# The start of an eight-core attention and feed-forward kernel: unit order, an early transpose and the order of the loads

**Profiler page.** The page is one execution under the profiler, slowest core; times in us unless marked ns, Lnnn a source line. Parts: engine busy times, 40 slices in busy tenths (PEclk is TensorE's granted clock), DMA queues, the critical chain, the costliest instruction groups (busy, mean ns, idle before and its releaser), DMA issues.

```text
span 1413.6 us, 24345 instructions; the slowest of 8 cores (1409.4 to 1413.6 us)
## 1 busy us (share of the span) xinstructions
PE 1393.2 (99%) x7814; PEld 748.5 (53%) x7814; DVE 786.7 (56%) x1301; ACT 715.8 (51%) x1011; POOL 117.5 (8%) x133
## 2 busy tenths in 40 slices
PE   6999999999999999999999999999999999999999
PEld 3665744754664564474475466444444444444444
DVE  4795477568579859868976975775501001001111
ACT  4773699789767758757767766774300000000000
POOL 1100000000000000000000000000012111121232
PEclk9999999999999999999999999999999999999999
DMA  9945254454234434424425220049373643545354
GB/s 230 286 146 90 70 140 105 106 134 105 61 97 91 113 81 94 94 77 105 113 69 120 75 46 16 16 151 244 91 245 105 134 127 90 118 117 113 92 150 133
DMA packets 56056, 162.16 MB, mean 115 GB/s; under 512 B 6144, under 2 KB 14464, under 8 KB 51840
## 3 DMA queue, kind: packets, MB, share of 16 engines
q1 hardware_dynamic: 35776, 83.80, 21.1%
q0 software_dynamic: 9360, 54.53, 19.5%
q10 hardware_dynamic: 10800, 22.29, 4.2%
HBM read 157.45 MB, written 36.70 MB: 137 GB/s over the span
## 4 chain that ended last, share of the span: by engine, by line
PE 94%; DMA 3%; DVE 1%; ACT 1%; issue 1%; DVEq 0%; SPq 0%; ACTq 0%; POOLq 0%
PE pj L339 31%; PE pj L329 15%; PE sc L495 7%; PE sc L464 6%; PE pv L495 4%; PE pj L495 4%; PE pj L464 3%; PE pv L464 3%; PE pv L387 3%; PE sc L363 3%; PE sc L364 3%; PE pv L388 3%; PE pj L319 2%; DMA xst<-x 2%; DMA xa<-x 2%; PE sc L356 1%
## 5 line engine op out<-in xcount | busy, mean ns | idle before, releaser
L578 ACT ACTIVATE et<-sc,bias 128x1024 bf16<-128x1024 f32 x320 | 314.2, 985 | 150.2 <-PE sc L364 92.0
L339 PE MATMUL pj<-xnT,wk_s 128*128 128x512 bf16 x1024 | 245.9, 382 | 4.7 <-DVE xnT L707 4.7
L329 PE MATMUL pj<-wv_s,xnT 128*128 128x256 bf16 x2048 | 244.3, 273 | 0.4 <-issue 0.4
L339 PE MATMUL pj<-xnT,wq_s 128*128 128x512 bf16 x1024 | 242.5, 379 | 0.0
L329 PEld LDWEIGHTS pj<-wv_s,xnT 128*128 128x128 bf16 x2048 | 199.4, 98 | 44.0 <-issue 1.1
L724 DVE TENSOR_TENSOR tt<-rr,tab_s 128x1024 bf16<-128x1024 bf16 x128 | 156.4, 1222 | 38.7 <-ACT rr L553 36.9
L339 PEld LDWEIGHTS pj<-xnT,wk_s 128*128 128x128 bf16 x1024 | 99.6, 98 | 118.7 <-issue 8.1
L339 PEld LDWEIGHTS pj<-xnT,wq_s 128*128 128x128 bf16 x1024 | 99.3, 98 | 114.0
L744 DVE TENSOR_TENSOR acc<-acc,et 128x1024 f32<-128x1024 f32 x96 | 117.4, 1223 | 52.3 <-ACT et L578 50.4
L833 DVE TENSOR_TENSOR ob<-sc,xa 128x512 f32<-128x512 f32 x32 | 21.9, 691 | 185.8 <-PE sc L495 137.4
L923 POOL TENSOR_TENSOR xa<-xa,bs 128x512 f32<-128x512 f32 x64 | 80.7, 1263 | 354.8 <-DMA xa<-x 243.5
(11 more groups left out here) (105 smaller groups left out, 1572.2 us busy)
## 6 DMA issues: line engine op xcount, KB each, us to landing
wst<-wf SPq DMA_DIRECT2D x64, 512.0 KB, 5.0
xst<-x POOLq DMA_DIRECT2D x16, 1024.0 KB, 11.5
xa<-x SPq DMA_DIRECT2D x64, 256.0 KB, 5.0
y<-ob ACTq DMA_DIRECT2D x64, 256.0 KB, 4.9
wv_s<-wv POOLq DMA_DIRECT2D x8, 1024.0 KB, 11.4
wk_s<-wk POOLq DMA_DIRECT2D x16, 512.0 KB, 7.7
wq_s<-wq POOLq DMA_DIRECT2D x16, 512.0 KB, 7.4
wtT_scr<-qt SPq DMA_DIRECT2D x32, 256.0 KB, 2.8
```

What stands on the lines that cost most here:

```text
L329: mm = e.matmul(bank[:, (k // 16) * 256:(k // 16 + 1) * 256], cols(xnT, eb * S + tile * 128, 128, NT * S), cols(wv, eb * 256, 256, NT * 25 ...
L339: mm = e.matmul(bank[:, :], cols(w, (a % 2) * NT * 128 + s * 128, 128, NT * 256), cols(xnT, s * S + c * 512, 512, NT * S), start=(s == 0), ...
L578: e.activation(out=ET[x % NET][:, 0:n], in_=sc[:, 0:n], func=AF.Exp, scale=INV_SQRT_D, bias=bias3[:, :]).then_inc(aE, 1)
```

**Old kernel.**

| | before |
|---|---|
| median of 3 runs (lowest to highest) | 1416.32 us (1415.63 to 1417.82) |
| the profiled execution: its time | 1415.13 us |
| the profiled execution: span of the slowest core | 1413.6 us |
| busy PE / DVE / ACT / POOL | 99% / 56% / 51% / 8% |
| chain that ended last: PE / DMA / DVE / ACT | 94% / 3% / 1% / 1% |
| PE busy in 0 to 10, 10 to 20, ... 50 to 60 us | 7.08, 6.96, 9.12, 5.34, 9.35, 9.56 us |
| PE busy in 60 to 80, 80 to 100 and 100 to 120 us | 20.00 us each |
| granted clock in 20 to 30, 30 to 40, 40 to 50 us | 1.00, 0.70, 0.96 |
| DMA share in 10 to 80 us; in 80 to 100 us | 0.99 to 1.03; 0.14 |

**Task.**

```python
xn = _layernorm(x, axis=-1)
q = (xn @ wq).reshape(B, S, H, D); k = (xn @ wk).reshape(B, S, H, D); v = (xn @ wv).reshape(B, S, H, D)
q = apply_rope(q); k = apply_rope(k)
scores = einsum('bqhd,bkhd->bhqk', q, k) / sqrt(D) + causal
out = einsum('bhqk,bkhd->bqhd', softmax(scores), v).reshape(B, S, E)
scale = mean(abs(weight)); w_t = clip(round(weight / (scale + EPS)), -1, 1)
y = x + out @ wo + (xn @ (w_t * scale).T + bias)
```

**Patch.** The order of the 24 units, the place of the transposes between them, the order of ScalarE's and VectorE's work to match, the order of the weight loads among the x tiles, and the x tile that each part of the table waits for are changed. The units themselves and everything after the first phase stay. Unit numbers in the program (as in `units(0, 2)`) are places in the list `UNITS`.

```diff
 
 UNITS = []
 
-UNITS += [("V", 0, 0), ("K", 0, 0), ("V", 0, 1), ("K", 1, 0), ("V", 0, 2), ("Q", 0, 0)]
-UNITS += [("V", 0, 3), ("K", 0, 1), ("K", 1, 1), ("V", 0, 4), ("Q", 1, 1), ("Q", 0, 1)]
-UNITS += [("K", 1, 2), ("Q", 1, 2), ("V", 0, 5), ("Q", 0, 2), ("V", 0, 6), ("V", 0, 7)]
-UNITS += [("K", 0, 3), ("Q", 1, 3), ("Q", 1, 0), ("K", 0, 2), ("Q", 0, 3), ("K", 1, 3)]
+UNITS += [("V", 0, 0), ("V", 0, 1), ("K", 1, 0), ("V", 0, 2), ("K", 0, 0), ("Q", 0, 0)]
+UNITS += [("V", 0, 3), ("K", 1, 1), ("Q", 0, 1), ("V", 0, 4), ("Q", 1, 1), ("Q", 1, 0)]
+UNITS += [("K", 1, 2), ("V", 0, 5), ("Q", 0, 2), ("K", 0, 1), ("Q", 1, 2), ("V", 0, 6)]
+UNITS += [("K", 0, 2), ("V", 0, 7), ("Q", 0, 3), ("K", 0, 3), ("Q", 1, 3), ("K", 1, 3)]
 NSTART = len(UNITS)
 for g_ in range(1, NP):
     UNITS += [("V", g_, u) for u in range(8)]
@@ TensorE
                 transpose_tile(1)
                 keep_running(8)
                 transpose_tile(2)
-                keep_running(12)
-                units(0, 1)
+                keep_running(8)
                 transpose_tile(3)
-                units(1, 2)
+                keep_running(4)
+                units(0, 2)
                 transpose_tile(4)
                 units(2, 3)
                 transpose_tile(5)
-                units(3, 5)
+                units(3, 4)
                 transpose_tile(6)
+                units(4, 5)
                 transpose_tile(7)
-                units(5, 7)
+                units(5, 6)
                 transpose_tile(8)
-                units(7, 8)
+                units(6, 8)
                 transpose_tile(9)
-                units(8, 10)
+                units(8, 9)
                 transpose_tile(10)
+                units(9, 10)
                 transpose_tile(11)
                 units(10, 12)
                 transpose_tile(12)
-                units(12, 13)
+                units(12, 15)
                 transpose_tile(13)
-                units(13, 14)
+                units(15, 16)
                 transpose_tile(14)
-                units(14, 15)
+                units(16, 17)
                 transpose_tile(15)
-                units(15, NSTART)
+                units(17, NSTART)
@@ ScalarE (the rest of the hunk puts the same calls in the order of the new units)
                 rstd_of(3)
                 evac_first_half(2)
                 normalize(3)
+                evac_first_half(3)
                 evac_unit(0)
-                evac_first_half(3)
                 rstd_of(4)
                 normalize(4)
+                rstd_of(5)
                 evac_unit(1)
                 evac_first_half(4)
-                rstd_of(5)
                 normalize(5)
                 evac_unit(2)
+                evac_first_half(5)
                 rstd_of(6)
-                evac_first_half(5)
                 normalize(6)
+                rstd_of(7)
                 evac_unit(3)
-                rstd_of(7)
+                evac_first_half(6)
...
@@ VectorE
                 stats(3)
                 evac_second_half(1)
                 evac_second_half(2)
+                evac_second_half(3)
                 stats(4)
-                evac_second_half(3)
                 stats(5)
                 evac_second_half(4)
                 stats(6)
-                rotate(1)
                 evac_second_half(5)
                 stats(7)
-                rotate(3)
                 evac_second_half(6)
                 stats(8)
                 evac_second_half(7)
                 stats(9)
-                rotate(5)
                 evac_second_half(8)
                 stats(10)
+                rotate(2)
+                stats(11)
                 evac_second_half(9)
-                stats(11)
+                rotate(4)
+                evac_second_half(10)
+                stats(12)
+                evac_second_half(11)
+                rotate(5)
                 rotate(7)
-                stats(12)
-                evac_second_half(10)
-                evac_second_half(11)
+                rotate(8)
+                evac_second_half(12)
                 stats(13)
                 stats(14)
                 stats(15)
-                evac_second_half(12)
-                rotate(8)
+                rotate(10)
                 evac_second_half(13)
-                rotate(10)
                 rotate(11)
+                rotate(12)
                 evac_second_half(14)
-                rotate(12)
+                rotate(14)
                 evac_second_half(15)
-                for u in (13, 15, 18, 19, 20, 21, 22, 23):
+                for u in (15, 16, 18, 20, 21, 22, 23):
@@ GpSimd
                     e.tensor_tensor(out=XA[a % 4][:, :], in0=XA[a % 4][:, :], in1=BS[cb % 2][:, :], op=ALU.add).then_inc(gB, 1)
 
-
-                for t in range(NT):
+                def load_x(t):
                     if t >= 4:
                         e.wait_ge(aN, t - 3)
                     e.dma_start(out=XS[t % 4][:, :], in_=bass.AP(x_d.tensor, t * 128 * E, [[E, 128], [1, E]])).then_inc(dX[t % 4], 16)
-                    if t == 3:
-                        load_wv(0)
-                    if t == 4:
-                        load_head(wk, wk_d, 0, dWk)
-                    if t == 6:
-                        load_head(wk, wk_d, 1, dWk)
-                    if t == 8:
-                        load_head(wq, wq_d, 0, dWq)
-                    if t == 9:
-                        load_head(wq, wq_d, 1, dWq)
+
+
+                load_x(0)
+                load_x(1)
+                load_x(2)
+                load_x(3)
+                load_wv(0)
+                load_x(4)
+                load_x(5)
+                load_head(wk, wk_d, 1, dWk)
+                load_x(6)
+                load_x(7)
+                load_head(wk, wk_d, 0, dWk)
+                load_x(8)
+                load_head(wq, wq_d, 0, dWq)
+                load_x(9)
+                load_x(10)
+                load_x(11)
+                load_head(wq, wq_d, 1, dWq)
+                load_x(12)
+                load_x(13)
+                load_x(14)
+                load_x(15)
                 for g in range(1, NP):
 
@@ SyncE
 
                 e.dma_start(out=idn[:, :], in_=idn_d).then_inc(dC, 16)
-                e.wait_ge(dX[3], 16)
+                e.wait_ge(dX[2], 48)
                 load_tab(0)
-                e.wait_ge(dX[3], 32)
+                e.wait_ge(dX[0], 64)
+                load_tab(2)
+                e.wait_ge(dX[0], 64)
                 load_tab(1)
-                e.wait_ge(dX[2], 48)
-                load_tab(2)
+                e.wait_ge(dX[0], 64)
                 load_tab(3)
```

More of the change, by code:

```diff
@@ L602, in _ @@
                 normalize(3)
+                evac_first_half(3)
                 evac_unit(0)
-                evac_first_half(3)
                 rstd_of(4)
                 normalize(4)
+                rstd_of(5)
                 evac_unit(1)
                 evac_first_half(4)
-                rstd_of(5)
                 normalize(5)
                 evac_unit(2)
+                evac_first_half(5)
                 rstd_of(6)
-                evac_first_half(5)
                 normalize(6)
+                rstd_of(7)
                 evac_unit(3)
-                rstd_of(7)
+                evac_first_half(6)
                 normalize(7)
-                evac_first_half(6)
                 evac_unit(4)
@@ L623, in _ @@
                 evac_unit(5)
+                evac_first_half(8)
                 rstd_of(9)
                 normalize(9)
-                evac_first_half(8)
                 evac_unit(6)
-                evac_unit(7)
-                evac_first_half(9)
                 rstd_of(10)
                 normalize(10)
+                evac_first_half(9)
+                evac_unit(7)
+                rstd_of(11)
+                evac_first_half(10)
+                normalize(11)
                 evac_unit(8)
-                rstd_of(11)
-                normalize(11)
                 evac_unit(9)
-                evac_first_half(10)
                 evac_first_half(11)
@@ L640, in _ @@
                 evac_unit(10)
+                evac_unit(11)
+                evac_first_half(12)
+                evac_unit(12)
                 rstd_of(13)
                 normalize(13)
-                evac_first_half(12)
-                evac_unit(11)
+                evac_unit(13)
                 rstd_of(14)
@@ L647, in _ @@
                 evac_first_half(13)
-                evac_unit(12)
                 rstd_of(15)
+                evac_unit(14)
                 normalize(15)
                 evac_first_half(14)
-                evac_unit(13)
-                evac_unit(14)
+                evac_unit(15)
+                evac_unit(16)
                 evac_first_half(15)
-                for u in range(15, NSTART):
+                for u in range(17, NSTART):
                     evac_unit(u)
```

**Forecast.** First DMA, then TensorE was taken to bound the start; about 123 us without waits plus 4.2 us of waits ends the phase at about 127, 3.1 us earlier, giving 1413.0 us, between 1409.0 and 1416.5.

**Effect.** New time over old: 1.0030, so close to no change.

| | before | after |
|---|---|---|
| median (lowest of the runs) | 1415.51 us (1414.59) | 1420.32 us (1416.95) |
| ratio to before, 95% interval | 1 | 1.0030 (1.0021 to 1.0039) |
| profiled execution: its time, span of the slowest core | 1415.13, 1413.6 us | 1416.95, 1415.4 us |
| start of the first scores matmul, mean of 8 cores (lowest to highest) | 128.72 us (126.92 to 130.43) | 130.47 us (128.15 to 132.89) |
| span less that start, per core | 1282.5 to 1284.2 us | 1282.5 to 1284.3 us |

The kernel became slower by 0.3%: some 4.2 us by the ratio, 4.8 us by the medians. The profiled execution is the fastest of the runs after, so it shows less than the whole loss. The last two rows of the table place the loss: everything behind the first phase takes the same time on every core in both kernels, and the first phase ends later.

What follows compares the result with a forecast made beforehand.

Steps and rivals of the forecast that it cites:

- The first phase is limited by DMA and then by TensorE: Start up to the first scores: first DMA bounds, then TensorE; phase ends 3.1 us earlier, and this reaches the end.
- 24 units of 3.5 us and 13 transposes of 1 us: TensorE's work before the first scores: some 95 us of the phase's 103.6 us, so about 8.5 us are lost.
- The first keys unit's wait of 4.66 us: TensorE's wait for tile 3's second half, then 2.5 us extra at the lower clock; the change takes both losses away.
- The first V unit starts at about 29 us: After tile 3's transpose from 27.05 us and four fillers; without a wait, units and 12 transposes would end at about 123.
- waits of 0.7 us at tile 4's transpose: TensorE's remaining waits for loads: about 0.7, 1.2 at tile 6's transpose, 2.3 at the first queries unit, 4.2 in all.
- no drop of the clock: TensorE in the first phase: the remaining waits, 4.2 us in all, bring no lower clock.
- the way to the other side: Late table delays VectorE's rotations, then evacuations and TensorE, 4 us more than gained: 1420 us; slower by over 0.2%: 0.10.
- 3.5 us per MiB: Price of loads among the x tiles, from tile 5 and 1 MiB of keys weights taking 6.93 us.

**Why the prediction was wrong.**

The forecast was 1413.0 us (1409.0 to 1416.5), faster than before; measured were 1420.32 us, 0.3% over it. The main cause of the measured outcome: the change asks for the first part of the rotation's table only after x tile 10 has landed, and VectorE's program puts the first rotation, which needs that part, ahead of a copy that TensorE needs. On the slowest core of the profiled execution this cost TensorE a wait of 3.86 us, and 2.64 us more for the V unit (values projection) behind it, which ran at the lower clock (6.29 us instead of 3.65): 6.5 us in all. With that one load asked for after tile 7 instead, and nothing else moved, the kernel took 1413.33 us against 1420.32; with the load left late and only VectorE's first rotation moved behind that copy it took 1415.05.

Point by point:

- **The first phase is limited by DMA and then by TensorE, and what it gains reaches the end.** Right for the loss: from the first scores to the end the cores took 1282.5 to 1284.2 us before and 1282.5 to 1284.3 after. A gain did not reach the end whole. With the rotation moved behind the copy the first phase ended 1.6 us earlier than before on the mean, but two cores waited 2.7 us near 976 us for an x tile, and their spans were 1413.3 and 1414.0 us although their first phases (to 126.38 and 126.89 us) were short. The time was 1415.05 us, no difference to before that the interval can tell.
- **24 units of 3.5 us and 13 transposes of 1 us are some 95 us.** With these rounded terms the sum is 97. The 95 is right by the steps from start to start in the trace before (3.45 to 3.50 us a unit, 0.89 a transpose).
- **The first keys unit's wait of 4.66 us for tile 3's copy and its slow 6.02 us go away.** Right: two V units run at that place, and the keys unit behind them takes the usual time. The copy was late because of tile 4's statistics, as said: with that order alone changed it came at 31.32 us, not 35.03. But the wait had a second cause behind it. In that run the keys unit still waited 2.22 to 3.94 us for its weights, and the kernel took 1414.75 us, 0.9994 of before (0.9984 to 1.0004). What covers the wait for the weights in the changed kernel must be the new order of units or of weight loads; no run had either alone.
- **The first V unit starts at about 29 us; waits of 0.7 us at tile 4's transpose, 1.2 at tile 6's and 2.3 at the first queries unit; no drop of the clock.** Right in kind up to 68.92 us, with waits half as long as forecast. The first V unit started at 29.51, tile 4's transpose waited 0.61, the V unit of tiles 4 and 5 waited 1.04, tile 8's transpose 0.68: 2.3 us where 4.2 were forecast. The queries unit waited on none of the eight cores. Without the late wait and the slow unit the phase would have ended at about 132.89 - 3.86 - 2.64 = 126.4 us (an estimate), where about 127 was forecast. With the first table part asked for earlier the kernel came to 1413.33 us, near the 1413.0 forecast, but partly by luck: it was 2.3 us under before, not 3.1, and the waits at the queries unit were there again, on five cores.
- **The step that failed: the late table was given no term in the sum.** It was only named as the way to the other side, with 1420 us and a chance of 0.10 for slower by over 0.2%, and 1420.32 came. The path named there was rotations, then evacuations, then TensorE. With the rotation moved behind the copy that path was the one left, and it held TensorE for at most 1.73 us with no lower clock. The path that cost 3.86 us, a copy that stood behind the rotation, was not named, so it is luck in part that the number fitted. The trace of before had the durations for a term. Its DMA view (issue, engine, count, size, median us to landing) gives the table's parts, in the same full stretch (DMA share 0.99 to 1.03):

```profile
tab_s<-tab SPq DMA_DIRECT2D x4, 512.0 KB, 10.8
```

  The median hides a range of 7.9 to 12.5 us over the four parts. In the changed kernel tile 10 landed at 57.03 us; 57.1 + 10.8 is 67.9. Behind it VectorE's order has the rotation (about 1.7 us), tile 11's statistics (about 3.1) and the copy (0.7), all three as long in the trace before, which makes 73.4, while TensorE is free for that V unit at about 70. That is a hole of 3.4 us, measured 3.86. The 57.03 and the 70 are from the trace after. By the prediction's own landings tile 10 would come later still, near 61 us (two tiles behind the queries weights at 54), so its own numbers called for this term. The only price that it had for a load was the rate, 3.5 us per MiB, which makes 1.75 us for this half MiB, as if nothing shared the engines with it.
- **A second miss: the time is that of the worst of eight cores, and the sum was made for one.** The same wait came out between 1.18 and 4.97 us from core to core, and the lower clock, of which none was forecast, came on four of the eight. So the late table was paid at its high end.

The Trainium skill, in DMA: Bandwidth & Descriptors, section "Issuing engines are not separate DMA queues", says that transfers issued from different engines run on the same DMA engines and interleave. The trace agrees: 512 KB from SyncE's queue took 10.95 us beside GpSimd's queue, at a DMA share of 0.99.

**What to carry to other kernels.**

In this kernel a load moved later had to be priced by its issue plus the time to landing that the same transfer has in a stretch with equally busy DMA engines (10.8 us for half a MiB), not by its bytes over the rate (1.75 us). Then walk the program of the engine that waits for it: the cost is set by what stands behind that wait in its order, so put work that a busy engine needs ahead of work that can wait. Before a visible wait is booked as a gain, look for the second cause behind the one that the profile names.

**What the runs showed of the hardware.**

- The granted clock fell in or just behind some holes of TensorE's work and not at others of the same length. In the changed kernel it fell at the holes of 3.86 to 4.97 us (V units of 5.32 to 6.49 us behind them) and not at those of 1.18 to 3.15 us (units of 3.65 us). Elsewhere it fell at shorter ones: a hole of 2.64 us in the kernel before and one of 2.72 us with the whole table early each had a unit of 5.30 us behind them, while a hole of 2.64 us with the first table part early had a unit of the usual 3.61 us. So the length of a hole alone did not decide it.
- On core 0 of the changed kernel, where TensorE stopped at 69.98 us, the granted clock read 1.00 up to 72 us, 0.50 from 73 to 79 and 1.00 again from 80 on, and the matmuls of the V units took 272 ns at the one level and 417 at the other. The Trainium skill, in TensorE: Matmul & The Clock Gate, Part 1, says that the clock has two levels, 2.4 GHz busy and 1.2 GHz idle; the 1.00 and the 0.50 agree.
- The same program on eight cores had the same landing up to some 2 us apart: in one execution of the changed kernel the first rotation, which waited for the table on every core, started between 66.11 and 68.22 us.
- A load of 256 KB far behind the change (a piece of x for the output, near 976 us) held TensorE for a time that differed from core to core: 0 to 1.54 us before, 0 to 1.62 in the changed kernel, and up to 2.72 and 2.70 us in the two variants whose first phase ended earliest (the rotation behind the copy, the first table part earlier). So part of what these had won was lost there. Why these had the longest waits, no run shows.
